# Moving the time step to VectorE, pairing two more steps on GpSimd, and reordering the head and the expert tail of a Mamba and mixture-of-experts kernel

## The chip, the cores and the metric

The kernel runs on one core of one Trainium2 chip, in one launch. The metric is the device time of that launch in microseconds (us), as the median over runs; the trace is one further execution under the hardware profiler. Engines are named as in the rows: PE is TensorE, PEld its weight loads, DVE is VectorE, ACT is ScalarE, POOL is GpSimd and SP is SyncE, which only issues DMAs here.

## The reference, cut to what matters

`x` is 32 sequences of 128 tokens of 128 features, float32.

```python
h = adapter(x, language_id)                  # x + relu(x W1 + b1) W2 + b2, layer norm, gamma, beta
for i in range(4):                           # Mamba layers, 256 channels, 16 states
    xs, z = split(layer_norm(h) @ W_in[i].T)
    u  = silu(causal_conv4(xs) + conv_b[i])
    dt, B, C = split(u @ W_x[i].T)
    dt = softplus(dt @ W_dt[i].T + b_dt[i])  # kept as relu(v) + log(1 + exp(-abs(v)))
    s  = exp(dt * A) * s + dt * B * u        # a scan over the tokens, for each of 16 states
    y  = (sum over states of s * C) + u * Dp
    h  = (y * silu(z)) @ W_out[i].T + h
x = x + h
g = (1 - sg) * sum_e p[e] * expert_e(x) + sg * shared(x)   # dense: 8 experts and a shared one, gated FFN
x = x + top2_moe(g)                          # sparse: 8 experts, capacity 1024 rows each, gelu
```

## The kernel before, in words

The program has three parts one after another. The **wave** runs to about 2094 us, the **dense** part to about 2467 us, the **sparse** part to the end.

**The wave.** Channels stand on partitions, 512 tokens (a group of four sequences) in the free dimension. There are 8 groups and 4 layers, so 32 iterations: iterations 0 to 15 take groups 0 to 3 through the four layers, 16 to 31 groups 4 to 7. An iteration has 16 steps, k = 0 to 15: two halves of the channels by eight pairs of states. A step goes through four engines: ACT makes the decays (`decay`, L715); DVE multiplies dt*u, which ACT has put into PSUM, with B (`input_term`, L882), then scans (`scan_step`, L893); POOL multiplies the states with C (`weigh_states`, L1030); PE sums the states into PSUM with identity matmuls (`sum_states`, L454). A step brings two states, so PE needs two such matmuls, unless POOL adds the two products first (the "pair add", L1034). It does so from iteration 15 on in the steps that the list `PAIRED` names.

Beside its steps, each iteration prepares the next: projections and convolution (PE), silu and softplus (ACT, tables changed in between), and three 128x1024 operations on POOL: the time step `dt = dt + soft` (L1007, the last addition of the softplus), `dtu = dt * u` (L1012), the gating of y (L1017). Where each stands is written out by hand in tables by step:

```python
POOL_AT = {1: ["gate1"], 6: ["rstd"], 10: ["dt"], 11: ["dtu"], 12: ["gate0"]}
PAIRED = [0, 2, 3, 5, 7, 8, 9, 13, 14, 15]
```

From iteration 15 on (`FIRST`) the wave also streams the dense FFN of the first four groups through gaps: PE makes a gate tile (L487) and an up tile (L495), ACT copies the gate tile into a ring `sg` of `NSLG` buffers (`place_gate`, L728) and once an iteration takes the silu of nine of them (L735), DVE multiplies gate and up (`act_product`, L915), PE multiplies down (L502). The ring lies in the tile `late`; `place_gate(n)` waits until the down matmul of tile n - NSLG is done. Every fourth iteration (18, 22, 26, 30) begins with a change of group in this stream: a tile `xin` with the original x comes by DMA, POOL adds it, PE transposes, ACT puts the result into `h_res` (`place_x`, L721), and only then can the next gate matmul go.

**The head.** Before iteration 0 the adapter runs over all groups (`hidden`, `condition` on PE; `relu`, `copy_xT` on ACT; `adapt`, `place` on DVE), and with it the projections and the softplus of the first iteration.

**The sparse part.** Each of 8 experts has 1024 rows in two halves of 512. SP loads the rows `dx` of an expert (two buffers for each of two sources, so one expert ahead); DVE picks between the sources (L1595); PE transposes (L1547), DVE copies the transposes to SBUF as `dT` (L1612), PE multiplies up (L1552), ACT takes the gelu, PE multiplies down (L1560), DVE weighs the sums (`eos`, L1623) and POOL adds them into the output by eight indirect DMAs of 128 rows (L1531). POOL begins an expert only when all landings of the one before are in (`pool.wait_ge(added, 16 * NCH * e)`).

## Time and profile before

| | |
|---|---|
| median of 3 runs | 2650.12 us (2649.25 to 2652.75) |
| profiled execution, its own time | 2652.19 us |
| its span | 2650.4 us |
| mean granted TensorE clock | 0.951 |
| busy in the span | PE 89%, DVE 78%, POOL 77%, ACT 59% |

The shares are averages over three parts with different limits, so they bound nothing by themselves. A granted clock of 1.00 is 2.4 GHz, 0.50 is 1.2 GHz. An iteration of the wave is counted from the scan of its step 0 to the next one; iteration 24 (1528.06 to 1596.13 us) is the one looked at closely. In the rows the program's buffer numbers are left out, so `late` is both the ring and other tiles in that buffer.

### The profile page before, as it was taken

How to read it: one execution, taken by the hardware profiler on the slowest of the kernel's cores; microseconds unless marked ns; L12 is line 12 of the kernel's file. 1: busy time of each engine (PE TensorE's matmuls, PEld its weight loads, DVE VectorE, ACT ScalarE, POOL GpSimd, SP SyncE). 2: the span in 40 equal slices, each digit the busy share in tenths (PEclk: the TensorE clock that was granted, in tenths of full speed). 3: DMA queues.
4: the chain of work that ended last, by engine and by line, in shares of the span. 5: the costliest groups of instructions: out<-in, count | busy, mean ns of one | idle time of the engine just before them, and what ended most of it. 6: DMA issues, size and time to landing. Idle time of an engine off the chain costs nothing. (4 is left out here: it accounts for less than half of the span.)

```text
span 2650.4 us, 22739 instructions
## 1 busy us (share of the span) xinstructions
PE 2367.8 (89%) x6064; PEld 1052.7 (40%) x6064; DVE 2057.3 (78%) x2025; ACT 1563.2 (59%) x2433; POOL 2047.8 (77%) x1269
## 2 busy tenths in 40 slices
PE   6688988889888999999999999999998899999586
PEld 4233333333333333333343333333333344444364
DVE  4899999999999999988998999899989443333221
ACT  4676777777775667666666666666666233222132
POOL 4699999999997799988899888888889432321276
PEclk9799999999999999999999999999999999999798
DMA  7565455644556766666666666566666500100254
GB/s 232 191 212 204 157 181 203 215 170 142 173 184 215 245 230 232 232 222 215 222 235 222 214 224 226 207 219 226 224 231 205 179 21 9 36 10 9 65 113 64
DMA packets 216892, 464.88 MB, mean 175 GB/s; under 512 B 29436, under 2 KB 109122, under 8 KB 216770
## 3 DMA queue, kind: packets, MB, share of 16 engines
q1 hardware_dynamic: 204786, 455.30, 51.0%
q0 software_dynamic: 11264, 7.98, 1.9%
q8 instruction: 45, 0.74, 0.1%
q14 instruction: 77, 0.63, 0.1%
q10 hardware_dynamic: 720, 0.23, 0.0%
HBM read 440.00 MB, written 23.99 MB: 175 GB/s over the span
## 5 line engine op out<-in xcount | busy, mean ns | idle before, releaser
L893 DVE TENSOR_TENSOR_SCAN hh<-decays,psdB 128x1024 f32<-128x1024 f32 x512 | 1165.6, 2283 | 53.4 <-ACT decays L715 20.0
L1030 POOL TENSOR_TENSOR products<-hh,Clo 128x1024 f32<-128x1024 f32 x408 | 961.5, 2360 | 153.7 <-DVE hh L893 150.9
L454 PE MATMUL psY<-products,ident 128*128 128x512 f32 x1708 | 820.1, 604 | 90.2 <-POOL products L1030 54.9
L715 ACT ACTIVATE decays<-dt,Acur 128x508 f32<-128x508 f32 x1024 | 668.0, 708 | 5.9 <-DVE hh L893 5.5
L882 DVE TENSOR_TENSOR psdB<-psT,Blo 128x1024 f32<-128x1024 f32 x395 | 484.1, 1226 | 65.7 <-ACT psT L683 32.6
L454 PEld LDWEIGHTS psY<-products,ident 128*128 128x128 f32 x1708 | 320.3, 193 | 525.8 <-issue 369.4
L1458 DVE TENSOR_TENSOR ac<-sg,d_bank 128x512 f32<-128x512 f32 x135 | 92.8, 688 | 225.4 <-PE d_bank L1308 175.6
L434 PE MATMUL psW<-xnT,wcur 128*128 128x512 f32 x496 | 227.2, 600 | 34.9 <-ACT u L646 18.9
L1030 POOL TENSOR_TENSOR products<-hh,late 128x1024 f32<-128x1024 f32 x104 | 244.1, 2367 | 11.7 <-PE psY L454 11.7
L728 ACT ACTIVATE late<-psdB 128x512 f32<-128x512 f32 x153 | 90.6, 592 | 233.0 <-PE psT L502 177.8
L1034 POOL TENSOR_TENSOR products<-products 128x512 f32<-128x512 f32 x170 | 215.6, 1268 | 13.3
L1356 ACT ACTIVATE sg<-d_bank 128x512 f32<-128x512 f32 x135 | 80.6, 597 | 244.7 <-PE d_bank L1304 241.5
L487 PE MATMUL psdB<-h_res,fw 128*128 128x512 f32 x306 | 168.5, 634 | 17.5 <-ACT h_res L721 17.5
L495 PE MATMUL psdB<-late,fw 128*128 128x512 f32 x306 | 165.8, 625 | 6.0 <-DVE late L915 5.6
L1208 POOL TENSOR_TENSOR xw<-x1T,wbc 128x512 f32<-128x512 f32 x27 | 28.2, 1046 | 181.1 <-PE d_bank L1308 181.1
L502 PE MATMUL psT<-late,fw 128*128 128x512 f32 x306 | 163.7, 618 | 0.0
L434 PEld LDWEIGHTS psW<-xnT,wcur 128*128 128x128 f32 x496 | 92.9, 190 | 161.3 <-issue 105.5
L1531 POOL DMA_INDIRECT out<-eos,home x64 | 99.1, 1549 | 69.5 <-DVE eos L1623 45.1
L915 DVE TENSOR_TENSOR late<-late,psdB 128x512 f32<-128x512 f32 x153 | 104.0, 680 | 44.9 <-PE psdB L495 44.9
L463 PE MATMUL psW<-yg,wo 128*128 128x512 f32 x128 | 92.6, 864 | 43.4 <-ACT soft L666 42.0
L1308 PE MATMUL d_bank<-xw,wgu 128*128 128x512 f32 x256 | 130.7, 592 | 0.0
L1217 POOL DMA_INDIRECT disp<-tok,idx x64 | 62.7, 980 | 88.0 <-DVE idx L1436 70.2
(215 smaller groups left out, 3035.2 us busy)
## 6 DMA issues: line engine op xcount, KB each, us to landing
Blo<-rows SPq DMA_DIRECT2D x280, 512.0 KB, 6.0
Clo<-rows SPq DMA_DIRECT2D x280, 512.0 KB, 5.2
late<-rows SPq DMA_DIRECT2D x104, 512.0 KB, 6.5
wcur<-taps_l SPq DMA_DIRECT2D x31, 512.0 KB
fw<-in_Wg SPq DMA_DIRECT2D x36, 256.0 KB, 5.6
fw<-in_Wu SPq DMA_DIRECT2D x36, 256.0 KB, 4.5
fw<-in_Wd SPq DMA_DIRECT2D x36, 256.0 KB, 5.1
disp<-fw SPq DMA_DIRECT2D x16, 528.0 KB, 7.8
```

The lines of the kernel that those rows point to most:

```text
L434: ins = pe.matmul(at[:, :], lhsT=wcur[:, k, c * 128:(c + 1) * 128], rhs=xnT[:, :, k:k + T], start=(k == 0), stop=(k == NTAP - 1))
L454: ins = pe.matmul(psY[:, :], lhsT=ident[:, :], rhs=gg[k % NGB][:, j, :], start=False, stop=(k % NK == NK - 1 and j == last - 1))
L487: pe.matmul(psG, lhsT=fwg[:, e % NXW, f * 128:(f + 1) * 128], rhs=flat(n // NST), start=True, stop=True).then_inc(gated, 1)
L495: pe.matmul(psU, lhsT=fwu[:, e % NXW, f * 128:(f + 1) * 128], rhs=xw[:, e % NXW, :], start=True, stop=True).then_inc(upped, 1)
L502: pe.matmul(psD[:, :], lhsT=fwd[:, e % NXW, f, :], rhs=sg[:, n % NSLG, :], start=(n % NST == 0), stop=(n % NST == NST - 1 or n == NSTR - 1 ...
L715: ins = act.activation(dA[k % NDA][:, j, :, 1:T], dt[i % 2][:, c, :, 1:T], ACT.Exp, scale=Acur[i % 2][:, s:s + 1])
L882: dve.tensor_tensor(dB[b][:, :, :], (psT[c] if i < RING0 else psT[0])[:, :].unsqueeze(1).broadcast_to([128, 2, TOK]), tile(Blo, Bhi, slot( ...
L893: dve.tensor_tensor_scan(out=hh[k % NHB][:, :, :].rearrange("p c t -> p (c t)"), data0=dA[k % NDA][:, :, :, :].rearrange("p c q t -> p (c ...
L915: dve.tensor_tensor(sg[:, n % NSLG, :], sg[:, n % NSLG, :], psU, ALU.mult).then_inc(acted, 1)
L1030: ins = pool.tensor_tensor(gg[k % NGB][:, :, :], hh[k % NHB][:, :, :], tile(Clo, Chi, slot(i, s)), ALU.mult)
L1034: ins = pool.tensor_tensor(gg[k % NGB][:, 0, :], gg[k % NGB][:, 0, :], gg[k % NGB][:, 1, :], ALU.add)
L1308: pe.matmul(psU[r % 2][:, :], lhsT=up_w(h, e, f), rhs=xw[(NE1 * h + e) % NXW][:, :, :], start=True, stop=True).then_inc(upped, 1)
```

## The change: what it does

- **Head.** The adapter's group 7 and the first softplus change places: on PE `hidden(6)` goes ahead of the first `dt0` and `dt1` goes behind `condition(6)`; ACT and DVE follow. Some semaphores are merged.
- **Second half of the wave.** The time step goes from POOL (step 10) to DVE (behind the scan of step 11), for iterations 15 to 30; `dtu` on POOL moves from step 11 to step 12, behind `gate0`. `PAIRED` gains steps 4 and 10. The ring `sg` gets a 13th buffer; for that `xin` moves from `late` into `soft`, where the softplus keeps its logarithm, so its load is issued later (at step 13 in place of step 0, after the time step has read `soft`), and ACT's `dt0` of iterations 15, 19, 23, 27 and 31 waits until POOL has added x.
- **Sparse part.** Three buffers of `dx`, loaded up to two experts ahead, weights behind rows; expert 0's first halves come by loads of their own; PE transposes the next expert's first half before its down matmuls, so that the copies `dT` lie beside other work; the last half of the last expert is weighed and scattered in pieces of 128 rows. The loops are written out.

```diff
-NSLG = NB + 3
+NSLG = NB + 4
...
-POOL_AT = {1: ["gate1"], 6: ["rstd"], 10: ["dt"], 11: ["dtu"], 12: ["gate0"]}
+POOL_AT = {1: ["gate1"], 6: ["rstd"], 10: ["dt"], 11: ["dtu"], 12: ["gate0", "dtu_late"]}
...
-PAIRED = [0, 2, 3, 5, 7, 8, 9, 13, 14, 15]
+PAIRED = [0, 2, 3, 4, 5, 7, 8, 9, 10, 13, 14, 15]
...
-        xin = late[:, NSLG + NXW, :].rearrange("p (q d) -> p q d", q=G)
+        xin = soft[:, 0, :].rearrange("p (q d) -> p q d", q=G)
...
                 def load_x(d):
-                    if d == 0:
-                        sp.wait_ge(prod, NSTEP * RING0)
-                    at_least(sp, x1_ok, d)
+                    sp.wait_ge(dt_ok, FIRST + NF * d)
...
-                        if i % NF == (FIRST - 2) % NF and 0 <= d + 1 <= NDF and k == 0:
+                        if i % NF == (FIRST - 2) % NF and 0 <= d + 1 <= NDF and k == 13:
                             load_x(d + 1)
...
+                hidden(6)
                 pre(0, "dt0")
-                pre(0, "dt1")
-                hidden(6)
                 turn_x(7)
                 condition(6)
+                pre(0, "dt1")
...
                         at_least(act, dt_ok, t)
+                        if c == 0 and t >= FIRST and (t - FIRST) % NF == 0:
+                            act.wait_ge(x1_ok, (t - FIRST) // NF + 1)
...
+                def time_step(t):
+                    dve.wait_ge(ln_ok, t)
+                    whole = dt[t % 2][:, :, :, :].rearrange("p c q t -> p (c q t)")
+                    dve.tensor_tensor(whole, whole, soft[:, :, :].rearrange("p c t -> p (c t)"), ALU.add).then_inc(dt_ok, 1)
...
                         scan_step(i, k)
+                        if k == 11 and FIRST <= i < NIT - 1:
+                            time_step(i + 1)
...
-                            if what == "dt" and i + 1 < NIT:
+                            if what == "dt" and i + 1 < NIT and i < FIRST:
                                 time_step(i + 1)
-                            if what == "dtu" and i + 1 < NIT:
+                            if what == ("dtu" if i < FIRST else "dtu_late") and i + 1 < NIT:
                                 time_input(i + 1)
...
-        dx = [[sb(f"dx{c}_{p}", [128, NCH, RW]) for p in range(2)] for c in range(2)]
+        NDX = 3
+        dx = [[sb(f"dx{c}_{p}", [128, NCH, RW]) for p in range(NDX)] for c in range(2)]
...
+                def load_rows(e):
+                    p = e % NDX
+                    at_least(sp, evac, CR + NHT * (e - 2))
+                    lo = HC if e == 0 else 0
+                    if e == 0:
+                        for c in range(2):
+                            sp.dma_start(dx[c][p][:, 0:HC, :], A["disp"][c, e, 0:CAP // NHT].rearrange("(n p) d -> p n d", p=128)).then_inc(x_first, 16)
...
                     for n in range(NCH):
-                        if n % HC == 0:
-                            pool.wait_ge(evac, CR + NHT * e + n // HC + 1)
+                        h = NHT * e + n // HC
+                        if n % HC == 0 or last(h):
+                            pool.wait_ge(evac, CR + h + 1 + (n % HC if last(h) else 0))
...
+                turn(0, 0)
+                for e in range(NE):
+                    turn(e, 1)
+                    up(e, 0)
+                    up(e, 1)
+                    if e + 1 < NE:
+                        turn(e + 1, 0)
+                    down(e, 0)
+                    down(e, 1)
```

How the change moves instructions is shown at three places. The first is POOL's queue in the second half of the wave, around steps 9 to 13 of one iteration. In order before: the product and pair add of step 9, `scale` (a tile of the dense stream), the product of step 10, the time step `dt`, step 11, `dtu`, step 12, the gating `yg`, step 13 with its pair add.

```order
L1030 TENSOR_TENSOR products<-hh,Clo 128x1024
L1034 TENSOR_TENSOR products<-products 128x512
L1046 TENSOR_TENSOR late<-h_res,wbc 128x512
L1030 TENSOR_TENSOR products<-hh,Clo 128x1024
L1007 TENSOR_TENSOR dt<-dt,soft 128x1024
L1030 TENSOR_TENSOR products<-hh,Clo 128x1024
L1012 TENSOR_TENSOR dtu<-dt,u 128x1024
L1030 TENSOR_TENSOR products<-hh,Clo 128x1024
L1017 TENSOR_TENSOR yg<-yg,sz 128x512
L1030 TENSOR_TENSOR products<-hh,Clo 128x1024
L1034 TENSOR_TENSOR products<-products 128x512
```

The same stretch of POOL's queue in the changed kernel (its lines are seven higher):

```order
L1037 TENSOR_TENSOR products<-hh,Clo 128x1024
L1041 TENSOR_TENSOR products<-products 128x512
L1053 TENSOR_TENSOR late<-h_res,wbc 128x512
L1037 TENSOR_TENSOR products<-hh,Clo 128x1024
L1041 TENSOR_TENSOR products<-products 128x512
L1037 TENSOR_TENSOR products<-hh,Clo 128x1024 x2
L1024 TENSOR_TENSOR yg<-yg,sz 128x512
L1019 TENSOR_TENSOR dtu<-dt,u 128x1024
L1037 TENSOR_TENSOR products<-hh,Clo 128x1024
L1041 TENSOR_TENSOR products<-products 128x512
```

A pair add stands where the time step stood, nothing stands between the products of steps 11 and 12, and `dtu` comes behind the gating.

The second place is DVE's queue in the same stretch, from the scan of step 10 on. Before:

```order
L893 SCALAR_TENSOR_TENSOR hh<-decays,psdB 128x1024
L882 TENSOR_TENSOR psdB<-psT,Blo 128x1024
L893 SCALAR_TENSOR_TENSOR hh<-decays,psdB 128x1024
L882 TENSOR_TENSOR psdB<-psT,Blo 128x1024
L915 TENSOR_TENSOR late<-late,psdB 128x512
L893 SCALAR_TENSOR_TENSOR hh<-decays,psdB 128x1024
```

And after, where L915 is the time step and L920 the product of gate and up:

```order
L893 SCALAR_TENSOR_TENSOR hh<-decays,psdB 128x1024
L882 TENSOR_TENSOR psdB<-psT,Blo 128x1024
L893 SCALAR_TENSOR_TENSOR hh<-decays,psdB 128x1024
L915 TENSOR_TENSOR dt<-dt,soft 128x1024
L882 TENSOR_TENSOR psdB<-psT,Blo 128x1024
L920 TENSOR_TENSOR late<-late,psdB 128x512
L893 SCALAR_TENSOR_TENSOR hh<-decays,psdB 128x1024
```

One instruction is new, between the scan of step 11 and the input term of step 12; both of its inputs lie in SBUF.

The third place is PE in the sparse part, one expert before (the rows without a tile are PE's register and semaphore instructions in the loop):

```order
L1547 MATMUL e_bank<-ident,dx_1 128x128 x4
L1498 ISA
L1552 MATMUL e_bank<-dT,ewg 128x512
L1498 REGISTER_ALU
L1552 MATMUL e_bank<-dT,ewg 128x512
L1498 REGISTER_ALU
L1552 MATMUL e_bank<-dT,ewg 128x512
L1498 REGISTER_ALU
L1552 MATMUL e_bank<-dT,ewg 128x512
L1556 ISA
L1560 MATMUL e_bank<-ewd,ht 128x128 x16
```

And the beginning of the part after the change:

```order
L1568 MATMUL e_bank<-ident,dx_0 128x128 x8
L1578 MATMUL e_bank<-dT,ewg 128x512 x8
L1568 MATMUL e_bank<-ident,dx_1 128x128 x4
L1586 MATMUL e_bank<-ewd,ht 128x128 x32
L1568 MATMUL e_bank<-ident,dx_1 128x128 x4
L1578 MATMUL e_bank<-dT,ewg 128x512 x8
```

The transposes of a half no longer stand right ahead of the matmuls that read their copies: 32 down matmuls or another half's transposes lie between.

## Rows read from the trace of the kernel before

**Rows 1.** Windows: length, busy PE, PEld, DVE, ACT, POOL; granted clock; DMA share, GB/s.

```profile
1186.40:1940.65 754.25, 711.10 (x1637) 298.84 (x1636) 682.00 (x551) 510.80 (x781) 672.41 (x401) 0.95 0.67 225
1322.99:1389.60 66.61, 63.14 (x153) 26.71 (x152) 61.91 (x51) 46.19 (x71) 59.39 (x37) 1.00 0.70 235
1528.06:1596.13 68.07, 64.50 (x149) 27.06 (x148) 62.01 (x51) 46.27 (x71) 61.20 (x37) 0.95 0.68 225
...
1664.42:1735.78 71.36, 65.86 (x153) 27.96 (x152) 62.22 (x51) 46.76 (x71) 63.31 (x39) 0.93 0.62 212
...
1565.44:1568.86 3.42, 3.42 (x6) 0.89 (x4) 3.33 (x2) 0.60 (x1) 3.34 (x2) 0.50 0.41 153
1572.27:1575.68 3.41, 3.41 (x5) 1.35 (x4) 3.29 (x3) 3.38 (x7) 3.41 (x3) 0.50 1.05 384
...
1695.15:1701.98 6.83, 5.32 (x6) 1.85 (x6) 5.35 (x4) 4.80 (x9) 5.50 (x7) 0.50 0.04 10
```

**Rows 2.** Timeline of PE, iterations 24 and 25: start, us, instruction, [idle before].

```profile
1547.37 1.02 PE L495 MATMUL psdB<-late,fw 128*128 128x512 f32 x2
...
1564.37 1.12 PE L454 MATMUL psY<-products,ident 128*128 128x512 f32 x2 [2.03 <-POOL products L1034]
...
1571.36 2.86 PE L463 MATMUL psW<-yg,wo 128*128 128x512 f32 x4 [1.45 <-ACT soft L666]
...
1583.47 1.88 PE L454 MATMUL psY<-products,ident 128*128 128x512 f32 x4
...
1599.36 1.88 PE L454 MATMUL psY<-products,ident 128*128 128x512 f32 x4
```

**Rows 3.** Timeline of DVE in the same stretch.

```profile
1548.50 0.69 DVE L915 TENSOR_TENSOR late<-late,psdB 128x512 f32<-128x512 f32 x1 [1.15 <-PE psdB L495]
...
1576.74 1.23 DVE L882 TENSOR_TENSOR psdB<-psT,Blo 128x1024 f32<-128x1024 f32 x1
...
1578.48 2.28 DVE L893 TENSOR_TENSOR_SCAN hh<-decays,psdB 128x1024 f32<-128x1024 f32 x1
...
1594.39 1.23 DVE L882 TENSOR_TENSOR psdB<-psT,Blo 128x1024 f32<-128x1024 f32 x1 [1.48 <-ACT psT L683]
```

**Rows 4.** Timeline of POOL in the same stretch.

```profile
1551.46 2.37 POOL L1030 TENSOR_TENSOR products<-hh,Clo 128x1024 f32<-128x1024 f32 x1 [2.53 <-DVE hh L893]
...
1576.00 2.35 POOL L1007 TENSOR_TENSOR dt<-dt,soft 128x1024 f32<-128x1024 f32 x1
...
1596.25 1.26 POOL L1034 TENSOR_TENSOR products<-products 128x512 f32<-128x512 f32 x1
```

**Rows 5.** Timelines of ACT and PE in iteration 26.

```profile
1683.36 0.60 ACT L728 ACTIVATE late<-psdB 128x512 f32<-128x512 f32 x1 [1.68 <-PE psT L502]
...
1696.66 2.05 PE L487 MATMUL psdB<-h_res,fw 128*128 128x512 f32 x2 [4.05 <-ACT h_res L721]
```

**Rows 6.** Timelines of DVE and POOL in the dense part.

```profile
2142.30 0.19 DVE L1395 TENSOR_TENSOR r_score<-r_eq,r_rank 128x32 f32<-128x32 f32 x1
...
2142.75 2.52 DVE L1397 TENSOR_TENSOR r_m<-r_score,r_keep 128x32 f32<-128x32 f32 x1
...
2143.15 2.05 POOL L1208 TENSOR_TENSOR xw<-h_res,wbc 128x512 f32<-128x512 f32 x2
```

**Rows 7.** Timeline of PE in the head.

```profile
89.53 6.06 PE L434 MATMUL psW<-xnT,wcur 128*128 128x512 f32 x8 [16.06 <-DMA diag<-diags_l]
```

**Rows 8.** Sparse part: one piece of the chain that ended last, then timelines.

```profile
2482.90 5.30 DMA dx<-disp
...
2511.46 3.69 PE L1552 MATMUL e_bank<-dT,ewg 128*128 128x512 f32 x8 [1.03 <-DVE dT L1612]
...
2525.76 1.54 POOL L1531 DMA_INDIRECT out<-eos,home  x1 [3.00 <-DMA out<-eos,home]
...
2542.71 1.54 POOL L1531 DMA_INDIRECT out<-eos,home  x1 [2.47 <-DMA out<-eos,home]
...
2629.25 1.54 POOL L1531 DMA_INDIRECT out<-eos,home  x1 [2.79 <-DVE eos L1623]
```

More of the change, by code:

```diff
@@ L1489, in sparse_phase @@
         psT, psH, psE = bank[0:2], bank[2:6], bank[6:8]
-        x_ld = [sem("x_ld0"), sem("x_ld1")]
+        x_ld, x_first = [sem(f"x_ld{p}") for p in range(NDX)], sem("x_first")
         picked, homed, weighted, trans, copied, upped, gelud, downed, evac, added = (
@@ L1498, in at_least, with last, sums @@
                 eng.wait_ge(sm, v)
-        def experts(eng, body):
-            with eng.Fori(0, NE // 2) as j:
-                body(2 * j, 0, j)
-                body(2 * j + 1, 1, j)
+        def last(h):
+            return h == NHT * NE - 1
+        def sums(h, q, n):
+            return psH[q][:, 0:128] if last(h) else psE[h % NHT][:, 128 * q:128 * (q + n)]
         with nc.Block() as block:
@@ L1552, in up, with down @@
                         pe.matmul(psH[f][:, :], lhsT=wg[p][:, f * 128:(f + 1) * 128], rhs=dT[c][:, :], start=True, stop=True).then_inc(upped, 1)
-                def down(e, p, c):
-                    h = NHT * e + c
+                def down(e, c):
+                    h, p = NHT * e + c, e % 2
                     pe.wait_ge(gelud, CR + NF * (h + 1))
                     at_least(pe, evac, CR + h - 1)
-                    for q in range(4):
+                    for q in range(HC):
                         for f in range(NF):
-                            ins = pe.matmul(psE[c][:, q * 128:(q + 1) * 128], lhsT=ht[c][:, f, q * 128:(q + 1) * 128], rhs=wd[p][:, f, :], start=(f == 0), stop=(f == NF - 1))
-                    ins.then_inc(downed, 1)
-                def body(e, p, j):
-                    up(e, p, j, 0)
-                    up(e, p, j, 1)
-                    down(e, p, 0)
-                    down(e, p, 1)
-                experts(pe, body)
+                            ins = pe.matmul(sums(h, q, 1), lhsT=ht[c][:, f, q * 128:(q + 1) * 128], rhs=wd[p][:, f, :], start=(f == 0), stop=(f == NF - 1))
+                        if q == HC - 1 or last(h):
+                            ins.then_inc(downed, 1)
+                turn(0, 0)
[7 more added lines that the diff above has]
+                    down(e, 1)
             @block.scalar
@@ L1573, in _ @@
                 act.sem_inc(gelud, CR)
-                def body(e, p, j):
-                    for c in range(NHT):
-                        h = NHT * e + c
-                        at_least(act, downed, CR + h - 1)
-                        for f in range(NF):
-                            act.wait_ge(upped, CR + NF * h + f + 1)
-                            act.activation(ht[c][:, f, :], psH[f][:, :], ACT.Gelu).then_inc(gelud, 1)
-                experts(act, body)
+                for h in range(NHT * NE):
+                    c = h % NHT
+                    at_least(act, downed, CR + h - 1)
+                    for f in range(NF):
+                        act.wait_ge(upped, CR + NF * h + f + 1)
+                        act.activation(ht[c][:, f, :], psH[f][:, :], ACT.Gelu).then_inc(gelud, 1)
             @block.vector
@@ L1602, in address, with turned, weigh @@
                         dve.wait_ge(added, 16 * NCH * (e - 1))
-                    dve.tensor_copy(home[p][:, :], dx[1][p][:, :, D]).then_inc(homed, 1)
+                    dve.tensor_copy(home[p][:, :], dx[1][x][:, :, D]).then_inc(homed, 1)
+                def turned(e, c):
+                    h = NHT * e + c
+                    dve.wait_ge(trans, CR + h + 1)
+                    at_least(dve, upped, CR + NF * (h - 1))
+                    dve.tensor_copy(dT[c][:, :], psT[c][:, :]).then_inc(copied, 1)
+                def weigh(e, c):
+                    h, p = NHT * e + c, e % 2
+                    if c == 0:
+                        dve.wait_ge(weighted, e + 1)
+                    for lo, n in ((q, 1) for q in range(HC)) if last(h) else ((0, HC),):
+                        at = slice(HC * c + lo, HC * c + lo + n)
+                        dve.wait_ge(downed, CR + h + 1 + lo)
+                        dve.tensor_tensor(eos[p][:, at, :], sums(h, lo, n).rearrange("p (q d) -> p q d", q=n),
+                                          dx[1][e % NDX][:, at, D + 2].unsqueeze(2).broadcast_to([128, n, D]), ALU.mult).then_inc(evac, 1)
                 pick(0, 0)
+                turned(0, 0)
+                pick(0, 1)
                 for e in range(NE):
-                    p = e % 2
-                    for c in range(NHT):
-                        h = NHT * e + c
-                        dve.wait_ge(trans, CR + h + 1)
-                        at_least(dve, upped, CR + NF * (h - 1))
-                        dve.tensor_copy(dT[c][:, :], psT[c][:, :]).then_inc(copied, 1)
-                        if c == 0:
-                            pick(e, 1)
+                    turned(e, 1)
                     address(e)
@@ L1617, in _ @@
                         pick(e + 1, 0)
[L1618 to L1624 removed]
+                        turned(e + 1, 0)
+                        pick(e + 1, 1)
+                    weigh(e, 0)
+                    weigh(e, 1)
 def mega(nc, A, out):
```

77 lines of the change are left out of this document (39 added, 38 removed).

## The prediction

> **What bounds the kernel now.** The shares in the table name PE, but PE idles 11% of the span, so I went to windows of the wave's second half, where most of the change lies. There eleven iterations take 754.25 us, 68.6 each, and in each PE is busy 711.10 / 11 = 64.6, DVE 62.0, POOL 61.1 [rows 1]: three engines close together, and none full. Such a loop is bound by a chain that goes round through several of them, so I read the timelines of one ordinary iteration, number 24.
>
> The chain shows in its waits. PE finishes an up tile (begun at 1547.37) for which DVE had been waiting 1.15 us when it goes on at 1548.50 [rows 2, 3]. From there DVE and POOL have the word: DVE's product, the scan of step 5, and so on down to POOL's pair add of step 7. PE ran out of work meanwhile and goes on at 1564.37, after 2.03 idle, with the sum of step 7 [rows 2]. From then on PE has work without end, but for one wait of 1.45 on ACT [rows 2], up to the same up tile of the next iteration. So of the 68.07 of an iteration, DVE and POOL hold the chain for 15.9 (1548.5 to 1564.4) and PE for 52.2. **Only what shortens PE's work between the sum of step 7 and the up tile of step 5, or DVE's and POOL's between that tile and step 7, shortens an iteration.** Behind each idle the granted clock falls to 0.50, or 1.2 GHz, for 3.42 and 3.41 us [rows 1]. Half of that is lost, 1.7 each; iteration 21, where the clock was 1.00 throughout, took 66.61 [rows 1].
>
> **The change, part by part.**
>
> *Pair add of step 10.* It removes one state's matmuls from PE: the four matmuls at 1583.47 take 1.88, and two like the up tile's at 1547.37 take 1.02, so 0.86 goes [rows 2]. Is POOL's result there in time? The product of step 10 ended where the time step starts, at 1576.0 [rows 4]; with a pair add of 1.26 it ends at 1577.3, and PE comes at 1583.47: six us to spare. The work removed lies in PE's part of the chain, so it counts fully: 0.86 x 16 iterations (15 to 30) = **-13.7**.
>
> *Pair add of step 4.* Its sum on PE falls between the up tile and the idle of 2.03, where DVE and POOL hold the chain. PE only becomes idle sooner: 2.03 + 0.86 = 2.9. POOL's extra 1.26 lies in the 2.53 for which it waited ahead of step 5 [rows 4]. **0**; if that cover were gone, POOL's steps 5 to 7 would be late by up to 1.26.
>
> *The time step leaves POOL.* POOL loses 2.35 [rows 4] and gains two pair adds, 2.52, so its load stays as it was; the room for the pair adds is what the move buys.
>
> *The time step comes to DVE.* No DVE instruction of the wave reads two inputs from SBUF at 128x1024, so its price is bounded. The input term of the same size takes 1.23 with one input in PSUM [rows 3]; DVE is busy 62.0 of 68.07, so 1.2 more fits, and the wait of 1.48 at 1594.39 takes up the delay before the next iteration begins [rows 1, 3]. That is the lower bound: 1.2 of DVE's time, 0 on the chain. The upper bound comes from the dense part: DVE's L1397, a 128x32 operation with both inputs in SBUF, lasted 2.52 where L1395, alike in size, took 0.19, and it ended at 2145.27, just when two GpSimd multiplications one behind the other had ended (2143.15 + 2.05 = 2145.20) [rows 6]. So such an instruction can stand still beside GpSimd, even past the seam between two of its instructions.
>
> What is late next? DVE comes to the time step at 1576.7, where its input term stood [rows 3]; POOL is in the new pair add until 1577.3 and has the product of step 11 behind it. With no standstill the scan of step 12 (1578.48 [rows 3]) starts 1.2 late; if DVE gets in at the seam, 1.9 late; if the product goes first, until 1579.7, some 4.1 late. Behind that scan, which takes 2.28, POOL has five instructions of 2.35 and four of 1.26 (the product of step 12, the gating, `dtu`, products and pair adds of steps 13 to 15), 16.8 in all, up to the last pair add. PE takes that one in the second half of the group at 1599.36, so at 1600.2, and after the change 0.86 sooner, at 1599.4 [rows 2]. In the three cases POOL is done at 1598.8, 1599.5 and 1601.7: in time, in time but for 0.1, and 2.3 late. I take the middle case, 0 on the chain: only one instruction in the trace stood still in this way, and it was a short one; the third is the main rival.
>
> The Trainium skill has a rule on this, in "SBUF — State Buffer", section "Who interferes with whom": a VectorE instruction with two SBUF inputs contends with a GpSimd instruction that reads SBUF, whoever issues first holds the shared ports for the whole instruction, and the other blocks. L1397 agrees that it blocks; that it stood through two GpSimd instructions doesn't fit a turn at the seam [rows 6]. By the rule's letter the time is that of the middle case, 2627 in the end, and by the row that of the third, 2664.
>
> *The 13th buffer and `xin`.* Another buffer gives PE more time to free one, and ACT's waits for the ring go. ACT isn't on the chain of an ordinary iteration, so nothing comes of it there. In the four iterations that change groups (26 took 71.36, against 68.07 [rows 1]) PE waits 4.05 at 1696.66 for ACT's copy into `h_res`, and ACT had waited 1.68 for its ring at 1683.36 and then had work without a gap [rows 5]. By my estimate 0.3 of the 1.68 stays, as a wait for other tiles: 1.35 x 4 = **-5.4**. Bounds: 0, if `xin`, whose load is issued later, comes too late, though over 40 us lie between; and 1.68 x 4 = -6.7.
>
> *The head.* PE waits there 16.06 us for weights from DMA, until 89.53 [rows 7], behind the work that is reordered. **0**; at most some 3, if what ACT does behind that wait gets shorter.
>
> *The sparse part.* PE loses two waits per expert, of 1.03 [rows 8] and near it. But POOL can't follow: its starts 2525.76 and 2542.71 lie 16.95 apart, both behind a wait for landings [rows 8], that is with the sums there already. The changed kernel goes at this rate: 2525.76 + 6 x 16.95 = 2627.5 for the last expert, against 2629.25 [rows 8], -1.8. The first rows came in 5.30 us [rows 8]; with half the bytes I estimate two thirds of it, -1.8. What lies behind 2629.25 is POOL's own. Sum **-3.6**; bounds 0 and, were POOL not the limit, near 2 x 1.0 x 7 = -14.
>
> **Sum.** -13.7 - 5.4 - 3.6 = -22.7. The profiled execution took 2652.19, 2.1 above the median of the runs, so 2629.5 for such a one and 2627 for the median.
>
> **The rivals.**
>
> *GpSimd keeps DVE out (ends on the other side).* The third case above: PE waits 2.3 for the pair add of step 15, less 0.86 saved is +1.45 an iteration, +23 in sixteen, less the 9.0 of the other parts: +14, or 2664. It decides from 0.86 of waiting on. A further idle of PE could bring a further stretch at half clock, 1.7 x 16 = 27 on top. For it speaks L1397 [rows 6]; against it that this is one instruction.
>
> *The longer idle ahead of step 7 costs clock.* PE's 2.03 becomes 2.9; if the stretch at 0.50 lasts twice as long for it, 1.7 x 16 = 27 is lost: 2654. For it: around the 4.05 of iteration 26 the clock was down for 6.83. Against it: the idles of 1.45 and 2.03 cost the same [rows 1].
>
> *The clock stays up.* With other distances between the idles, iterations could go like number 21, at 1.00 [rows 1]: 1.5 less each, 24 in sixteen, 2603.
>
> *The pair adds do nothing*, because the chain then lies wholly with DVE and POOL: only the 9.0 is left, 2641.
>
> **How the numbers follow.** My forecast (2621 to 2635) has 0.45; GpSimd keeping DVE out 0.25 (2645 to 2690); clock lost 0.08 (2645 to 2656); clock kept 0.14 (2595 to 2615); pair adds without effect 0.08. A range from 2607 to 2664 leaves out half of the clock's gain and half of the main rival. What a measurement here can tell from no change is about 0.2%, or 5.3 us. Faster by more: 0.45 + 0.14 + 0.08, and 0.02 of the other two, 0.69. Same: 0.11, of the clock lost and the mild end of the main rival. Slower: the rest, 0.20.
>
> **What would show it.** Right: ordinary iterations of 67.2 us; PE's sum of step 10 in two rows; the time step on DVE no longer than 2 us and the scan behind it no more than 2 late; no wait of PE for POOL ahead of the sums of steps 13 to 15; an idle near 2.9 ahead of step 7; the wait for `h_res` near 2.7 in iteration 26; POOL's experts 17 us apart. Wrong: a time step of 4 us with a new wait of PE for the last pair adds; more than two stretches at 0.50 in an iteration; or PE waiting longer for step 7 because POOL came late to steps 5 and 6, which would mean that the pair add of step 4 wasn't hidden.

## The result, and the profile after

The changed kernel takes 2634.56 us (median of 4 runs, 2632.27 to 2635.29), the kernel before 2650.37 beside it: a ratio of 0.9938, with a 95% interval of 0.9925 to 0.9952, or 15.8 us less. The forecast was 2627, 23 us less: right in sign and within the range, at the edge of the case that it took (2621 to 2635); the gain that it forecast is larger than the measured one by almost half. The profiled execution took 2634.35, its span 2632.6, so the two spans differ by 17.8.

Where do the 17.8 lie? The windows of the wave's second half (from the first scan of iteration 15 to that of 31; length, busy PE, PEld, DVE, ACT, POOL, granted clock, DMA share, GB/s), first of the kernel before:

```profile
917.96:2010.74 1092.78, 1024.42 (x2362) 430.67 (x2361) 989.04 (x787) 739.28 (x1126) 978.21 (x580) 0.95 0.66 225
```

and of the changed kernel, with iterations 24 and 26 beside it:

```profile
919.05:1991.52 1072.47, 999.44 (x2299) 416.87 (x2297) 1010.04 (x804) 742.94 (x1130) 992.67 (x595) 0.96 0.68 229
...
1521.09:1587.67 66.58, 62.40 (x143) 25.75 (x142) 63.64 (x52) 45.21 (x69) 61.74 (x38) 0.95 0.68 229
...
1654.99:1721.99 67.00, 62.04 (x147) 26.13 (x146) 63.14 (x52) 45.80 (x72) 62.95 (x39) 0.95 0.70 231
```

These sixteen iterations give back 20.3 of 1092.78. The first number of each pair shows that they begin 1.1 later than before. From their end to the end of the span it is 2650.4 - 2010.74 = 639.7 before and 2632.6 - 1991.52 = 641.1 after: 1.4 lost, though the sparse part was meant to give 3.6. So the wave's second half did a little more than forecast (19.1), and everything around it cost 2.5. Counted from scan to scan, though, the 20.3 do not lie where the forecast put them: the four iterations with a change of group gave 13.5 (282.6 to 269.1) where it had 8.8, the twelve others 6.9 (810.2 to 803.4) where it had 10.3. Iteration 24 went from 68.07 to 66.58, iteration 26, with the change of group, from 71.36 to 67.00 [rows 1].

PE in iteration 24, the rows that answer to [rows 2]:

```profile
1557.22 1.12 PE L452 MATMUL psY<-products,ident 128*128 128x512 f32 x2 [2.51 <-POOL products L1041]
...
1564.21 2.84 PE L461 MATMUL psW<-yg,wo 128*128 128x512 f32 x4 [1.45 <-ACT soft L666]
...
1576.32 1.02 PE L452 MATMUL psY<-products,ident 128*128 128x512 f32 x2
...
1591.35 1.88 PE L452 MATMUL psY<-products,ident 128*128 128x512 f32 x4
```

The sum of step 10 (1576.32) is a pair of rows now, 1.02 for 1.88. The idle ahead of step 7 is 2.51, longer than 2.03 but not 2.9. From DVE's restart at 1541.36 (next rows) to that sum it is 15.9, as before, so the pair add of step 4 was hidden; PE's part of the iteration fell from 52.2 to 50.7. No row of PE between 1564.21 and 1591.35 shows an idle in brackets: nothing is late ahead of steps 13 to 15.

DVE and POOL around the time step in the same iteration, the rows that answer to [rows 3] and [rows 4]:

```profile
1541.36 0.69 DVE L920 TENSOR_TENSOR late<-late,psdB 128x512 f32<-128x512 f32 x1 [0.99 <-PE psdB L493]
...
1566.21 2.29 DVE L893 TENSOR_TENSOR_SCAN hh<-decays,psdB 128x1024 f32<-128x1024 f32 x1
1568.41 1.92 DVE L915 TENSOR_TENSOR dt<-dt,soft 128x1024 f32<-128x1024 f32 x1
...
1571.99 2.27 DVE L893 TENSOR_TENSOR_SCAN hh<-decays,psdB 128x1024 f32<-128x1024 f32 x1
```

```profile
1567.98 1.27 POOL L1041 TENSOR_TENSOR products<-products 128x512 f32<-128x512 f32 x1
1569.21 3.34 POOL L1037 TENSOR_TENSOR products<-hh,Clo 128x1024 f32<-128x1024 f32 x1
1574.34 2.36 POOL L1037 TENSOR_TENSOR products<-hh,Clo 128x1024 f32<-128x1024 f32 x1 [1.79 <-DVE hh L893]
```

Here DVE and POOL get in each other's way, and both directions can be read off. The time step begins at 1568.41, while POOL is in the pair add until 1569.25; it ends at 1570.33, so 1.08 after the pair add. And POOL's product of step 11, which begins at 1569.21, takes 3.34 where its like take 2.36: one more us, until the time step is done. So DVE got in at the seam between two POOL instructions, and the second one stood still. Over all sixteen, the time step took between 1.30 and 1.92 (the three times in this row are the shortest, the median and the longest, in ns):

```profile
L915 DVE TENSOR_TENSOR dt<-dt,soft x16: 1302/1388/1924, 964.6 to 1972.9; 128x1024 f32<-128x1024 f32 x16
```

Even the shortest were not undisturbed. All sixteen begin during the pair add and end 1.1 after it, so the duration only tells how long before the seam DVE came, as in the first:

```profile
963.52 1.26 POOL L1041 TENSOR_TENSOR products<-products 128x512 f32<-128x512 f32 x1
964.74 3.35 POOL L1037 TENSOR_TENSOR products<-hh,Clo 128x1024 f32<-128x1024 f32 x1
...
964.56 1.30 DVE L915 TENSOR_TENSOR dt<-dt,soft 128x1024 f32<-128x1024 f32 x1
```

Undisturbed it takes 1.20, as the kernel without the pair add of step 10 (the first experiment below) shows, where POOL is idle when the time step begins:

```profile
L915 DVE TENSOR_TENSOR dt<-dt,soft x16: 1198/1199/1201, 964.5 to 1987.3; 128x1024 f32<-128x1024 f32 x16
```

This is the case that the forecast took, and its main rival, that the product goes first, did not happen: a time step of 4 us would have shown it. The Trainium skill ("SBUF — State Buffer", "Who interferes with whom") has it that whoever issues first holds the shared ports for the whole instruction and the other blocks. Both durations agree with it here, more closely than L1397 in [rows 6] did.

In iteration 26 PE waits 3.31 where it waited 4.05 [rows 5] and the forecast had 2.7; ACT has no wait for the ring any more at the place where it had waited 1.68:

```profile
1671.79 0.59 ACT L728 ACTIVATE late<-psdB 128x512 f32<-128x512 f32 x1
...
1685.56 2.05 PE L485 MATMUL psdB<-h_res,fw 128*128 128x512 f32 x2 [3.31 <-ACT h_res L721]
```

Of an iteration at a mean clock of 0.93 a share of 0.14 is at half clock: 10.0 of 71.36 [rows 1]; at 0.95 it is 0.10, 6.7 of 67.00. One stretch of 3.4 is gone, which is 1.7 of time.

In the head, PE's wait for weights ends at 92.04, where it was 89.53 [rows 7]:

```profile
92.04 6.35 PE L432 MATMUL psW<-xnT,wcur 128*128 128x512 f32 x8 [20.36 <-DMA diag<-diags_l]
```

In the sparse part, the first add of each of the first five experts on POOL, and what DVE and SP do at the gap:

```profile
2487.75 1.60 POOL L1554 DMA_INDIRECT out<-eos,home  x1 [28.59 <-DVE eos L1646]
...
2504.81 1.54 POOL L1554 DMA_INDIRECT out<-eos,home  x1 [2.46 <-DMA out<-eos,home]
...
2521.81 1.54 POOL L1554 DMA_INDIRECT out<-eos,home  x1 [2.52 <-DVE home L1631]
...
2534.74 1.54 POOL L1554 DMA_INDIRECT out<-eos,home  x1 [0.30 <-issue]
...
2541.83 1.54 POOL L1554 DMA_INDIRECT out<-eos,home  x1 [5.54 <-DVE home L1631]
...
2560.04 1.54 POOL L1554 DMA_INDIRECT out<-eos,home  x1 [3.52 <-DVE home L1631]
```

```profile
2541.10 0.17 DVE L1631 CAST home<-dx 128x8 uint32<-128x8 f32 x1 [5.42 <-DMA out<-eos,home]
```

```profile
2535.01 0.99 SPq L1527 DMA_DIRECT2D dx<-disp  x2
2536.04 1.25 SPq L1532 DMA_DIRECT2D ewg<-in_w_gate  x1
```

The experts come 17.06, 17.00, 20.02 and 18.21 apart, not 16.95. At 2534.74 POOL issues the last add of its expert and then stands idle for 5.54, where it had stood 2.46 and 2.52 at the two gaps before; what DVE's row waits for is the same landing. From 2535.01 on SP's loads of the next rows and weights run. That they hold up the landing was the theory to test.

### The profile page after: what moved, and what is told of

Its sections match the earlier page's. It is cut to its first block and busy times, and to the rows that moved or that the text cites. A ratio compares the mean times of both kernels' runs of the same rounds, so it can differ in the third digit from the quotient of the medians.

```text
span 2632.6 us, 22468 instructions
## 1 busy us (share of the span) xinstructions
PE 2342.5 (89%) x5996; PEld 1039.8 (39%) x5996; DVE 2078.1 (79%) x2044; ACT 1561.9 (59%) x2432; POOL 2067.2 (79%) x1287
## 5 line engine op out<-in xcount | busy, mean ns | idle before, releaser
L1037 POOL TENSOR_TENSOR products<-hh,Clo 128x1024 f32<-128x1024 f32 x408 | 977.1, 2398 | 113.3 <-DVE hh L893 110.9
L452 PE MATMUL psY<-products,ident 128*128 128x512 f32 x1640 | 797.6, 608 | 93.9 <-POOL products L1037 51.0
L452 PEld LDWEIGHTS psY<-products,ident 128*128 128x128 f32 x1640 | 307.0, 193 | 514.7 <-issue 350.2
L1041 POOL TENSOR_TENSOR products<-products 128x512 f32<-128x512 f32 x204 | 258.8, 1269 | 16.0
L1037 POOL TENSOR_TENSOR products<-hh,late 128x1024 f32<-128x1024 f32 x104 | 244.1, 2366 | 16.2 <-PE psY L452 16.2
L689 ACT ACTIVATE yg<-psY 128x512 f32<-128x512 f32 x64 | 38.0, 594 | 192.5 <-PE psY L452 192.5
L920 DVE TENSOR_TENSOR late<-late,psdB 128x512 f32<-128x512 f32 x153 | 103.7, 678 | 40.8 <-PE psdB L493 40.7
```

What stands on the lines that cost most here:

```text
L452: ins = pe.matmul(psY[:, :], lhsT=ident[:, :], rhs=gg[k % NGB][:, j, :], start=False, stop=(k % NK == NK - 1 and j == last - 1))
L920: dve.tensor_tensor(sg[:, n % NSLG, :], sg[:, n % NSLG, :], psU, ALU.mult).then_inc(acted, 1)
L1037: ins = pool.tensor_tensor(gg[k % NGB][:, :, :], hh[k % NHB][:, :, :], tile(Clo, Chi, slot(i, s)), ALU.mult)
L1041: ins = pool.tensor_tensor(gg[k % NGB][:, 0, :], gg[k % NGB][:, 0, :], gg[k % NGB][:, 1, :], ALU.add)
```

## The experiments

All are the changed kernel with one thing undone or altered, unless they say otherwise, and each was timed beside the kernel before. "After" stands for 2634.56.

**Step 10 not paired.**

```diff
-PAIRED = [0, 2, 3, 4, 5, 7, 8, 9, 10, 13, 14, 15]
+PAIRED = [0, 2, 3, 4, 5, 7, 8, 9, 13, 14, 15]
```

> The changed kernel without the pair add of step 10 (step 4 stays paired). My theory, that this pair add shortens PE's part of the chain: 0.86 us more in each of 16 iterations, +13.7 against the changed kernel, so about 2648, and ordinary iterations back near 68.2. The rival, that the gain came from relieving POOL of the time step and from the ring: it stays near 2635, since POOL has even less to do.

Measured: 2645.62 (2643.58 to 2648.42, 10 runs), ratio to before 0.9977 (0.9967 to 0.9987): 11 slower than after. The sixteen iterations take 1086.72, 14.3 more than after, against 13.7 by the theory. Ordinary iterations are back at 68.3, as iteration 25 shows:

```profile
1596.09:1664.34 68.25, 64.09 (x148) 26.92 (x147) 63.13 (x53) 46.39 (x71) 60.44 (x37) 0.95 0.66 227
```

POOL has less to do here, 60.44, and it helps nothing. The rival falls: this pair add is worth its matmuls on PE.

**Step 4 not paired.**

```diff
-PAIRED = [0, 2, 3, 4, 5, 7, 8, 9, 10, 13, 14, 15]
+PAIRED = [0, 2, 3, 5, 7, 8, 9, 10, 13, 14, 15]
```

> The changed kernel without the pair add of step 4 (step 10 stays paired). My theory, that step 4 lies where DVE and POOL hold the chain: within 3 us of the changed kernel's 2634.6, with PE's idle ahead of step 7 shorter by 0.86 at unchanged iterations. The rival, that both pair adds count alike: +7 to +14, 2642 to 2648. The rival that the longer idle costs clock: 5 to 20 us faster.

Measured: 2628.71 (2627.06 to 2629.66, 4 runs), ratio 0.9914 (0.9895 to 0.9933): 5.9 faster than after. The theory, which had it within 3, and its first rival fall; the size is that of the second rival, but not its place. In the wave's second half it is the theory, 1071.81 against 1072.47. But in iteration 26 PE's wait is 2.74 where it was 3.31:

```profile
1683.03 1.99 PE L485 MATMUL psdB<-h_res,fw 128*128 128x512 f32 x2 [2.74 <-ACT h_res L721]
```

and by the two spans (2632.6 and 2627.8) most of the difference arises outside those iterations: the first scan of iteration 15 comes 1.2 sooner, which the edit can't reach, and the stretch behind the wave runs at a clock of 0.94, where the changed kernel had 0.90 (each window begins with the wave's last scan):

```profile
2048.75:2110.00 61.25, 54.00 (x140) 24.43 (x140) 20.90 (x51) 15.78 (x24) 15.24 (x46) 0.94 0.46 142
```

```profile
2051.48:2112.70 61.22, 55.27 (x136) 24.73 (x135) 18.73 (x44) 15.18 (x23) 15.23 (x46) 0.90 0.46 142
```

So the pair add of step 4 gives nothing in the wave. That it costs some us at the passage to the dense part, by where PE's idles and the stretches at half clock fall, is what these rows suggest; it is not shown, since the kernel of the first experiment, which keeps this pair add, has a passage at 0.94 too:

```profile
2064.98:2126.20 61.22, 54.41 (x140) 24.55 (x140) 21.41 (x51) 15.78 (x24) 15.35 (x47) 0.94 0.45 142
```

**12 buffers.**

```diff
-NSLG = NB + 4
+NSLG = NB + 3
```

> The changed kernel with 12 ring buffers (xin stays in its new place). By the trace after, the four group-change iterations lost about 3 us each, part as a shorter wait of PE for h_res and part as a stretch at half clock that is gone. My theory, that the 13th buffer did this: the waits near 4 and the third stretch come back in iterations 18, 22, 26 and 30, +8 to +13, 2643 to 2648, nothing in the other iterations. The rival, that the new place of xin and its load did it: no change, 2635.

Measured: 2647.11 (2645.62 to 2648.43, 10 runs), ratio 0.9984 (0.9975 to 0.9994): 12.5 slower than after. The wait and the third stretch (0.93) are back in iteration 26, and so is ACT's wait for the ring; iteration 25 ahead of it, at 67.09, has lost nothing:

```profile
1595.70:1662.79 67.09, 62.79 (x143) 26.04 (x143) 63.05 (x52) 46.38 (x71) 61.94 (x38) 0.95 0.71 232
1662.79:1733.37 70.58, 64.49 (x149) 27.23 (x148) 63.25 (x53) 46.77 (x71) 64.21 (x40) 0.93 0.69 225
```

```profile
1681.73 0.60 ACT L728 ACTIVATE late<-psdB 128x512 f32<-128x512 f32 x1 [1.69 <-PE psT L500]
...
1695.03 2.05 PE L485 MATMUL psdB<-h_res,fw 128*128 128x512 f32 x2 [4.62 <-ACT h_res L721]
```

The 13th buffer does it, not the new place of `xin`, which this kernel keeps. The sixteen iterations take 1085.50, 13.0 more than after: 11.1 of it in the four with a change of group, 1.9 in the others. Over the sixteen PE waits longer not only for `h_res` (18.8 in all, 13.4 after) but also for POOL's pair adds (us in all, times, the longest; first this kernel, then the changed one):

```profile
PE psY L452 <- POOL products L1041: 37.3, 30, 3.4
...
PE psY L452 <- POOL products L1041: 31.4, 18, 2.5
```

**The time step back on POOL**, at step 10 behind the pair add; DVE has none.

```diff
-                        if k == 11 and FIRST <= i < NIT - 1:
+                        if False:
                             time_step(i + 1)
...
-                            if what == "dt" and i + 1 < NIT and i < FIRST:
+                            if what == "dt" and i + 1 < NIT:
                                 time_step(i + 1)
```

> The changed kernel with the time step back on POOL, at step 10 behind that step's pair add, for all iterations; DVE has no time step. If the move is what makes room for the pair adds: POOL has 2.36 more in each iteration, its last pair adds come late, PE waits for POOL ahead of the sums of steps 13 to 15, +0.5 to +2 an iteration, 2642 to 2667. The rival, that POOL has room for all of it: 2635 or, since DVE is relieved of 1.3 to 1.9 and POOL of a standstill of 1.0, some us less.

Measured: 2631.89 (2631.12 to 2636.80, 4 runs), ratio 0.9934 (0.9913 to 0.9954): not slower than after, by the median 2.7 faster, which the ratios (after: 0.9938) do not tell apart. The sixteen iterations take 1071.47, and POOL is busy 1014.04 of them, 95%:

```profile
919.06:1990.53 1071.47, 997.83 (x2299) 416.68 (x2297) 988.84 (x788) 742.38 (x1129) 1014.04 (x611) 0.96 0.69 229
```

POOL has room for the time step and for both pair adds. The move to DVE, from which the change has its name, buys nothing.

**The head in its old order** (order of PE, ACT and DVE only; PE shown).

```diff
-                hidden(6)
                 pre(0, "dt0")
+                pre(0, "dt1")
+                hidden(6)
                 turn_x(7)
                 condition(6)
-                pre(0, "dt1")
```

> The changed kernel with the order of the head as before (PE, ACT and DVE; the merged semaphores stay). In the two traces the first scan came 1.6 us sooner after the change, but the second iteration's weights, and so iteration 1, 2.8 us later. If the new order did that (it delays the last adapter's load, the row spreads and the weights behind them): 2.8 us less than the changed kernel, 2632, with the weights as early as before. The rival, that the DMAs only happened to come later in that execution: no change of the time, 2634 to 2635, and iteration 1 begins as late as after the change or anywhere between.

Measured: 2633.67 (2630.70 to 2636.99, 5 runs), ratio 0.9935 (0.9921 to 0.9949): no difference from after. The weights come at 91.50 with the old order too:

```profile
91.50 6.21 PE L432 MATMUL psW<-xnT,wcur 128*128 128x512 f32 x8 [17.30 <-DMA diag<-diags_l]
```

So the 2.5 between 89.53 and 92.04 can't be put down to the new order; from one execution of each, chance in the DMAs isn't excluded.

**The sparse part as before** (all of the change's edits behind the dense part taken back).

```diff
-        NDX = 3
-        dx = [[sb(f"dx{c}_{p}", [128, NCH, RW]) for p in range(NDX)] for c in range(2)]
+        dx = [[sb(f"dx{c}_{p}", [128, NCH, RW]) for p in range(2)] for c in range(2)]
...
```

> The changed kernel with the sparse part as before. By the traces the new sparse part starts its first scatter 2.4 us sooner and loses 2.6 between the first and the last, so it should be worth nothing: 2634 to 2635, with experts 17.3 us apart and no landing that takes 5 us. The rival, my prediction's term: 3.6 us slower than the changed kernel, 2638.

Measured: 2635.58 (2634.34 to 2636.95, 5 runs), ratio 0.9940 (0.9926 to 0.9955): 1.0 slower than after, which is within the spread. The new sparse part is worth 1 us or nothing. In the trace its first add comes 3.3 sooner, counted from the first scan of iteration 31 (496.2 for 499.5 here), and 2.6 of that is lost from the first expert to the last (123.7 for 121.1).

**Loads wait for landings.**

```diff
                 for e in range(NE + 1):
+                    if e > 2:
+                        sp.wait_ge(added, 16 * NCH * (e - 2))
                     if e < NE:
                         load_rows(e)
```

> The changed kernel with one wait more on SP: from expert 3 on, the loads of rows and weights wait until the scatters of three experts before have landed, so that loads and last landings no longer run at the same time. If the collision of loads with landings cost the two long gaps of POOL (20.0 and 18.2 in place of 17.0): experts 17.0 apart throughout, 4 us less than the changed kernel, about 2630.5. The rival, that the landings took long for another reason: gaps of 5 us remain, no change, or slower because PE waits for rows.

Measured: 2646.05 (2644.36 to 2647.41, 11 runs), ratio 0.9980 (0.9971 to 0.9989): 11.5 slower than after. The wait held back the weights too, which the next expert on PE needs at once; at every second expert PE waits for them, and POOL for its sums:

```profile
2550.24 8.99 PE L1580 MATMUL e_bank<-dT,ewg 128*128 128x512 f32 x16 [6.31 <-DMA ewd<-in_w_down]
```

The edit brought a wait of its own and so told nothing on the landings. The next one mends it.

**Rows alone wait for landings**, weights first.

```diff
                 for e in range(NE + 1):
+                    if e > 2:
+                        load_weights(e - 1)
+                        sp.wait_ge(added, 16 * NCH * (e - 2))
                     if e < NE:
                         load_rows(e)
-                    if e > 2:
-                        load_weights(e - 1)
```

> The changed kernel with weights loaded ahead of rows, and from expert 3 on only the rows held back until the scatters of three experts before have landed. In the run that held back both, PE waited 6.3 to 6.8 us for weights at every second expert. If the collision of loads with landings costs POOL its two long gaps: experts 17.0 to 17.4 apart throughout, some 3 to 4 us less than the changed kernel, 2630 to 2632. The rival, that the landings are slow for another reason, or that the weights alone are enough to delay them: gaps of 18 to 20 remain, 2634 to 2636.

Measured: 2631.76 (2630.10 to 2633.36, 6 runs), ratio 0.9936 (0.9920 to 0.9952): 2.8 faster than after by the medians, not told apart by the ratios (0.9936 and 0.9938). The trace decides here: from the first expert to the last it is 120.7 in place of 123.7, and the experts come 17.1, 17.1, 17.7, 17.3, 17.2, 17.2 and 17.1 apart; the one that had taken 20.02:

```profile
2520.40 1.54 POOL L1555 DMA_INDIRECT out<-eos,home  x1 [2.62 <-DVE home L1632]
...
2538.11 1.54 POOL L1555 DMA_INDIRECT out<-eos,home  x1 [2.52 <-DVE home L1632]
```

The long landings were the loads' doing.

**Only the pair add of step 10**, on the kernel before.

```diff
-PAIRED = [0, 2, 3, 5, 7, 8, 9, 13, 14, 15]
+PAIRED = [0, 2, 3, 5, 7, 8, 9, 10, 13, 14, 15]
```

> The kernel before with step 10 paired, and nothing else (time step on POOL, 12 buffers, old head and sparse part). By the sum of my prediction -13.7, 2637. By what the changed kernel with 12 buffers showed (2647, with ordinary iterations of 67.2 but group-change iterations of 70 to 71), less: -5 to -8, 2643 to 2646. The rival, that POOL has no room for it while it keeps the time step: 2650 or slower, with a wait of PE for POOL behind step 10.

Measured: 2638.53 (2638.06 to 2641.72, 7 runs), ratio 0.9963 (0.9950 to 0.9976): 12.0 less than the 2650.52 of the kernel before beside it, 9.8 by the ratio (6.4 to 13.3), and with the time step still on POOL. In the trace the sixteen iterations are 8.7 shorter, not 13.7, and PE waits 7.9 longer for POOL's pair adds than in the kernel before (first row of waits), so the rival of this run holds in part:

```profile
917.07:2001.12 1084.05, 1008.22 (x2331) 422.46 (x2330) 988.16 (x788) 740.12 (x1126) 995.51 (x596) 0.96 0.68 227
...
PE psY L454 <- POOL products L1034: 25.0, 14, 2.3
...
PE psY L454 <- POOL products L1034: 32.9, 29, 2.2
```

**Only the 13th buffer**, with `xin` in `soft`, on the kernel before (the lines of `NSLG`, `xin`, `load_x` and `dt0` of the change).

```diff
-NSLG = NB + 3
+NSLG = NB + 4
...
```

> The kernel before with the 13th buffer, and xin moved into soft with its later load, and nothing else. My prediction's term: -5.4, 2645. By the changed kernel with 12 buffers, which was 12.5 slower than with 13: -8 to -13, 2637 to 2643, with group-change iterations of 68 to 69 and two stretches at half clock in place of three. The rival, that the 13th buffer only helps beside the pair add of step 10: no change, 2650.

Measured: 2646.34 (2642.77 to 2647.48, 10 runs), ratio 0.9985 (0.9974 to 0.9995): 4.2 less than before, near the forecast's 5.4 and not the 8 to 13 that the run with 12 buffers had suggested. Its sixteen iterations are shorter by 7.2 in the trace: the four with a change of group by 9.8, while the others are longer by 2.6. PE's waits for `h_res` go from 16.2 to 10.9 (first the kernel before, then this one); for POOL's pair adds it waits no longer than before; and ACT's waits for its ring, 174.3 in the kernel before (last row), are all gone:

```profile
920.31:2005.88 1085.57, 1023.24 (x2361) 431.34 (x2360) 990.87 (x787) 741.44 (x1128) 977.46 (x580) 0.95 0.67 226
...
PE psdB L487 <- ACT h_res L721: 16.2, 4, 4.1
...
PE psdB L485 <- ACT h_res L721: 10.9, 4, 2.7
...
PE psY L452 <- POOL products L1034: 25.3, 14, 2.1
...
ACT late L728 <- PE psT L502: 174.3, 61, 4.4
```

**Time step on POOL and step 4 not paired**, the edits of two experiments above together on the changed kernel.

> The changed kernel with the time step back on POOL and without the pair add of step 4: of the second half's changes only the pair add of step 10 and the 13th buffer are left. The two runs that undid one of these gave 2631.9 and 2628.7, against 2634.6. If neither part has any share in the gain: 2626 to 2630, DVE with more idle, PE's idle ahead of step 7 near 2.1. The rival, that the move of the time step is what makes room for the pair add of step 10 once other slack is gone: slower than 2634.6.

Measured: 2631.48 (2630.02 to 2633.98, 4 runs), ratio 0.9932 (0.9911 to 0.9953): 3.1 faster than after by the medians, within the intervals of the ratios, and a little above the 2626 to 2630 expected. With the pair add of step 10, the 13th buffer and the later `dtu` left of the second half's edits, the whole gain is there by the runs, and 18.3 of the 20.3 in the trace. That is more than the 8.7 and 7.2 of the two alone, and PE's waits for POOL's pair adds are short again:

```profile
918.56:1993.05 1074.49, 1010.61 (x2331) 424.11 (x2329) 989.05 (x788) 742.41 (x1130) 994.07 (x595) 0.96 0.68 229
...
PE psY L452 <- POOL products L1041: 26.5, 18, 2.2
```

Beside the time step on POOL alone (2631.89) nothing is gained by unpairing step 4.

**Step 4 not paired, and rows waiting for landings.**

> The two edits that gained on the changed kernel together: step 4 not paired, and the rows of the sparse part held back until the scatters of three experts before have landed. They lie in different parts of the program, so if each gain is the edit's own, they add: 2634.6 - 5.9 - 2.8 = 2626, with experts 17.0 to 17.7 apart. The rival, that the gain of step 4 came from chance (where stretches at half clock fall, and when the head's DMAs land): 2629 to 2632, the gain of the rows alone.

Measured: 2627.39 (2625.12 to 2629.99, 6 runs), ratio 0.9916 (0.9897 to 0.9934): 7.2 faster than after, between the two expectations and nearer to the sum. Beside the rows alone (0.9936) the gain of step 4 is there again, 4.4 by the medians, and so is the passage at a clock of 0.94; and the experts take 120.7 from the first to the last again. From the kernel with only step 4 unpaired (0.9914) this one can't be told apart by its ratio to before. Every run of either lies below the fastest run of the changed kernel (2632.27), though the intervals of the ratios still overlap.

## Why the prediction came out as it did, point by point

**Pair add of step 10, -13.7: the mechanism right, the size only beside the 13th buffer.** In the traces it is worth 14.3 when it is undone and 11.1 on top of the 13th buffer (1085.57 to 1074.49, with `dtu` later), but 8.7 when it stands alone; in the runs 11 undone and 12.0 alone, 9.8 by the ratio. The step that PE's matmuls between the sum of step 7 and the up tile set the iteration holds. That the work removed "counts fully" does not hold with 12 buffers, where PE's waits for POOL grew by 7.9. Part of each number can be clock: the kernel without this pair add spends 109.2 of the sixteen iterations at half clock, the changed one 95.6, and no run separates that from the matmuls.

**Pair add of step 4, 0: right in the iterations, incomplete beyond.** Undoing it left the wave's second half as it was, but gained 5.9 in the runs, and 4.4 beside the rows that wait for landings. Most of it lies behind the sixteen iterations, 638.1 for 641.1, which was not in the sum. The cause stays open: with the time step on POOL, undoing it gained nothing (2631.48 for 2631.89), and a passage at 0.94 came in a kernel that keeps this pair add too.

**The time step on DVE, 0 on the chain: right, and by the case that I took.** 1.30 to 1.92 on DVE against 1.20 undisturbed, one us of standstill on POOL, no new wait on PE.

**"The room for the pair adds is what the move buys": wrong.** With the time step on POOL and both pair adds the kernel is no slower. I had counted POOL's load, not its slack where it matters, at the last pair add: by [rows 2] and [rows 4] that was done at 1597.5 and PE took it at 1600.2, so 2.7 were free for the one pair add, of 1.26, that had no other cover. How much of the slack is there hangs on the ring: with step 10 paired, PE's waits for POOL's pair adds are 32.9 (time step on POOL) and 37.3 (on DVE) with 12 buffers, and 26.5 and 31.4 with 13. The room came with the buffer and not with the move.

**13th buffer, -5.4: the wait as forecast, its effect on ordinary iterations missed.** PE's waits for `h_res` are 5.3 shorter when the buffer stands alone (16.2 to 10.9) and 5.4 in the changed kernel (18.8 to 13.4, where the pair add of step 4 adds 2.6: without it they are 10.8). The iterations with a change of group gained more, 9.8 and 11.1; a stretch at half clock that isn't there any more, which I had not priced, accounts for up to 1.7 in each. I had also written that nothing comes of ACT's waits for the ring in an ordinary iteration. That holds while step 10 is not paired: PE's waits for POOL's pair adds are 25.0 with 12 buffers and 25.3 with 13. With step 10 paired they are 6 shorter with 13 buffers. That fits the 13.0 which the buffer gives in the changed kernel, against 7.2 alone: most of the difference lies in the ordinary iterations, 1.9 shorter there and 2.6 longer alone. How a wait of ACT for the ring comes to make POOL's sums late is not shown; DVE stands between them, and its waits for ACT's copies of dt*u fall from 32.6 to 2.5 with the buffer.

**Head, 0: right,** as the old order showed.

**Sparse part, -3.6: the term that was mis-sized; it gave 1 or nothing.** The first expert did start sooner, 496.2 after the first scan of the last iteration (2487.75 - 1991.52), against 497.4 before and 499.5 with the old sparse part behind the new wave. But the rate of 16.95 was taken from two experts whose landing nothing disturbed, while the change moves the loads of rows and weights to where the last adds land. That a landing takes longer beside loads is the cost that I left out: two gaps made 3.0 and 1.2 more. Holding the rows back returned 3.0 of it in the trace, 2.8 in the runs.

**The sum.** -22.7 was forecast, -17.8 came in the spans. Of the 4.9 between them, 5.0 lie behind the sixteen iterations (-3.6 forecast, +1.4 measured) and 1.1 ahead of them; the sixteen themselves did 1.2 better (-20.3 for -19.1). That these two came so close is luck in part: the twelve ordinary iterations fell 3.4 short of the forecast, the four with a change of group went 4.7 beyond it. And the clock had no term in the sum, though stretches at half clock make up 109.2 of the sixteen iterations before and 95.6 after; half of the difference, 6.8, is an upper estimate of what it gave, by the prediction's rule that half of such a stretch is lost. From the spans' -17.8 to the medians' -15.8 it is another 2.0, since the profiled execution of before stood 1.8 above the median that the later runs give.

## What to carry to other kernels

Follow the chain round the engines, and let an edit count only where its engine holds the chain: of two equal pair adds one gave 9 to 14 us in sixteen iterations, the other nothing. Before an operation is moved to make room, look for the room: the slack of an instruction is the time until its reader comes, not the idle share of its engine. And when loads are issued sooner, look for what will then be landing: a rate read from undisturbed landings doesn't hold for a schedule that moves the loads onto them. Try edits alone as well as undone: the pair add and the buffer were worth 8.7 and 7.2 apart, 18.3 together.

## What the runs showed of the hardware that I had not expected

- A DVE addition of two 128x1024 SBUF operands took 1.20 when POOL was idle as it began, and 1.30 to 1.92 when it came during a POOL addition, each time until 1.1 after that addition; the POOL product behind took 3.34 in place of 2.36, and 3.25 in the first case. In the second DVE got in at the seam each time, unlike L1397 in [rows 6], which stood through two POOL instructions.
- POOL waited 5.54 for the landing of an expert's last indirect adds when 1.6 MB of loads (two of 528 KB, two of 256 KB) were issued right behind them, against 2.5 otherwise; holding back the rows, two thirds of it, was enough.
